# Routed experts in 47 blocks of 128 tokens with moving weights; Q and K bias and rotary halves off TensorE

**Trace summary.** One profiled execution on the slowest core, in us unless ns is written; L12 is line 12 of the kernel. 1 busy time (PEld: TensorE's weight loads), 2 busy tenths in 40 slices (PEclk: granted clock), 3 DMA queues, 4 the chain that ended last, 5 costly groups with the idle time before them and its releaser, 6 DMA issues.

```text
span 3589.3 us, 50113 instructions; the slowest of 8 cores (3527.3 to 3589.3 us)
## 1 busy us (share of the span) xinstructions
PE 3186.9 (89%) x19330; PEld 1811.4 (50%) x19330; DVE 1126.2 (31%) x1655; ACT 807.1 (22%) x1146; POOL 741.5 (21%) x786
## 2 busy tenths in 40 slices
PE   6999978899999796999999986898799999995985
PEld 3444333344344342444777755676577777772332
DVE  6222245566355330111121211121111221112676
ACT  4222255676333200000111110111111111110111
POOL 0000100000000013001333332332333333321233
PEclk9999989999999897999999998999999999997997
DMA  8487699999555864886983999899871940007876
GB/s 237 54 100 94 82 149 111 109 110 113 139 169 149 170 124 76 143 130 156 253 211 115 211 248 220 207 243 218 215 202 52 262 103 13 2 19 174 293 279 226
DMA packets 119510, 554.70 MB, mean 155 GB/s; under 512 B 45868, under 2 KB 54780, under 8 KB 72048
## 3 DMA queue, kind: packets, MB, share of 16 engines
q0 software_dynamic: 93984, 434.02, 62.6%
q1 hardware_dynamic: 25296, 117.48, 9.4%
HBM read 1013.88 MB, written 216.05 MB: 343 GB/s over the span
## 4 chain that ended last, share of the span: by engine, by line
PE 72%; DMA 16%; DVE 6%; issue 4%; ACT 1%; POOL 1%; POOLq 0%; DVEq 0%; ACTq 0%; SPq 0%
PE f_ps L1239 22%; PE f_ps L1075 12%; PE f_ps L1253 10%; PE qkv_ps L468 8%; DMA xg<-ln_scratch,gidx 7%; PE f_ps L674 4%; DMA x_scratch<-ao 4%; PE l_ps L610 3%; PE av_ps L612 3%; PE s_ps L598 3%; DMA yg<-y_scratch 2%; DVE rl L632 2%; PE d_ps L1423 2%; PE tr_ps L1217 2%; DMA ds<-sw 1%
## 5 line engine op out<-in xcount | busy, mean ns | idle before, releaser
L1239 PE MATMUL f_ps<-xT,w 128*128 128x256 bf16 x7936 | 903.1, 275 | 46.1 <-issue 37.1
L1239 PEld LDWEIGHTS f_ps<-xT,w 128*128 128x128 bf16 x7936 | 780.0, 99 | 165.1 <-issue 65.0
L1075 PE MATMUL f_ps<-qT,ring 128*128 128x512 bf16 x2048 | 453.0, 383 | 50.8 <-issue 33.8
L1253 PE MATMUL f_ps<-w,hb 128*128 128x512 bf16 x1984 | 433.7, 379 | 9.1 <-DVE ys L1288 2.3
L1301 DVE SCALAR_TENSOR_TENSOR hb<-f_ps,rbt,gt 128x256 bf16<-128x256 f32 x248 | 119.9, 484 | 890.1 <-PE f_ps L1239 778.7
L1075 PEld LDWEIGHTS f_ps<-qT,ring 128*128 128x128 bf16 x2048 | 201.1, 98 | 300.4 <-issue 65.0
L1268 ACT ACTIVATE gt<-f_ps,rbt 128x256 bf16<-128x256 f32 x248 | 118.0, 476 | 937.7 <-PE f_ps L1239 688.2
L623 ACT ACTIVATE PT<-s_ps 128x1024 bf16<-128x1024 f32 x272 | 278.6, 1025 | 162.5 <-PE s_ps L598 162.5
L1253 PEld LDWEIGHTS f_ps<-w,hb 128*128 128x128 bf16 x1984 | 191.8, 98 | 241.2 <-issue 15.4
L1423 PE MATMUL d_ps<-ds,hT 128*128 128x512 bf16 x1024 | 244.1, 394 | 58.1 <-DMA ds<-sw 41.3
L1166 POOL DMA_INDIRECT w<-rwb_scratch,widx x186 | 184.9, 994 | 518.1 <-PE f_ps L1239 438.0
(11 more groups left out here) (170 smaller groups left out, 2303.2 us busy)
## 6 DMA issues: line engine op xcount, KB each, us to landing
rwb_scratch<-rwa POOLq DMA_DIRECT2D x96, 1024.0 KB
x_t<-x SPq DMA_DIRECT2D x32, 1024.0 KB, 9.0
yg<-y_scratch POOLq DMA_DIRECT2D x16, 2048.0 KB, 14.4
ring<-sw POOLq DMA_DIRECT2D x32, 512.0 KB, 6.8
x_scratch<-ao SPq DMA_DIRECT2D x16, 1024.0 KB, 12.8
xe<-x_scratch SPq DMA_DIRECT2D x16, 1024.0 KB, 14.6
out<-o SPq DMA_DIRECT2D x16, 1024.0 KB, 4.8
wslot<-wq POOLq DMA_DIRECT2D x16, 512.0 KB, 6.8
```

The lines of the kernel that those rows point to most:

```text
L1075: m = e.matmul(self.fps[2 + G % 4], w[:, i * 128:(i + 1) * 128], self.ln2T[:, i * T + tc * 512:i * T + (tc + 1) * 512], start=(i == 0), st ...
L1239: m = e.matmul(pp[:, 0:BLK], self.w[:, r * 2048 + i * 128:r * 2048 + (i + 1) * 128], self.xT[:, x0 + i * BLK:x0 + (i + 1) * BLK], start=(i ...
L1253: m = e.matmul(pp, self.hb[:, h0 + fg * BLK + k * 128:h0 + fg * BLK + (k + 1) * 128], self.w[:, (16 + 2 * dc) * 2048 + fg * 512:(16 + 2 * ...
```

**Old kernel.**

| what | value |
|---|---|
| time, median of 3 runs | 3564.88 us (3547.04 to 3589.64) |
| the profiled execution's own time | 3590.89 us |
| span of the profiled core | 3589.3 us (cores 3527.3 to 3589.3) |
| PE busy | 3186.9 us, 89% |
| DVE, ACT, POOL busy | 1126.2, 807.1, 741.5 us |
| DMA packets | 554.70 MB |
| HBM read, written | 1013.88 MB, 216.05 MB |
| routed matmuls run | from 1713.6 to 3232 us of the span |
| chain of waits, PE | 72% of the span |
| chain of waits, DMA | 16%, of which row gather xg<-ln_scratch 7% |

**Reference program.**

```python
q = x @ Wq.T + bq; k = x @ Wk.T + bk            # x is a layer norm; 16 Q heads, 4 K/V heads of 128
rot = concatenate([-right, left], axis=-1)      # halves of a head
q = q * cos + rot * sin                         # and k alike
...
def _experts_all(x, g, gb, w1, b1, w2, b2):     # D = 2048, F = 1024
    y = gelu(einsum('bsd,edf->bsef', x, g) + gb, approximate=False)
    y = y * (einsum('bsd,edf->bsef', x, w1) + b1)
    return einsum('bsef,efd->bsed', y, w2) + b2
aff = sigmoid(einsum('bsd,de->bse', x, wa)); topk_p, topk_i = top_k(aff, 2)
routed = einsum('bsed,bse->bsd', experts(x), combine)
return x + shared + routed
```

**Patch.** Routed stage: 47 blocks of 128 slots (47 again fits any routing). The tokens are stationary in gate and up too and 512 columns of weights move; so the hidden rows come out with the token on the partition, and eight PE transposes a block turn them for the down matmul. The bias of gate and up is added by a 96-row one-hot matmul from a table of all experts (`tb`, three bf16 parts of the float32 bias, made during the shared stage). The layout of the weights in HBM is changed to suit; sizes and the bf16 copy stay. Each block has one gather and one scatter. The shared experts' weight ring has 5 slots in place of 6. Q and K: ScalarE adds the bias as it evicts, and VectorE multiplies each half from the other half's partitions; both extra matmuls go.

```diff
-BLK = 256
-TPB = BLK // 128
+BLK = 128
 NB = (2 * T - NE) // BLK + NE
 def tensor_qk(self, e):
                 for i in range(DT):
-                    e.matmul(pp, w[:, i * 128:(i + 1) * 128],
-                             self.ln1T[...], start=(i == 0), stop=False)
-                e.matmul(pp, b, self.ones[0:1, 0:512], start=False, stop=True
-                         ).then_inc(s.p_q, 1)
-                if idx >= 1:
-                    self.tensor_swap(e, idx - 1)
+                    m = e.matmul(self.qps[idx % 4], w[:, i * 128:(i + 1) * 128],
+                                 self.ln1T[...], start=(i == 0), stop=(i == DT - 1))
+                m.then_inc(s.p_q, 1)
 def scalar_qk(self, e):
...
+            e.activation(self.qtmp[:, pb * 512:(pb + 1) * 512], self.qps[idx % 4],
+                         AF.Identity, bias=self.bqk[:, oc:oc + 1]).then_inc(s.a_qa, 1)
 def vector_qk(self, e):
...
+            e.tensor_tensor(self.ropet, qa, self.ccb[:, tc * 512:(tc + 1) * 512],
                             ALU.mult).then_inc(s.v_t1, 1)
+            e.tensor_tensor(self.qsw[0:64, :], qa[64:128, :], sn[64:128, :], ALU.mult
+                            ).then_inc(s.v_t1, 1)
+            e.tensor_tensor(self.qsw[64:128, :], qa[0:64, :], sn[0:64, :], ALU.mult
+                            ).then_inc(s.v_t1, 1)
+            e.wait_ge(s.v_t1, 3 * idx + 3)
+            e.tensor_tensor(dst[:, tc * 512:(tc + 1) * 512], self.ropet, self.qsw, ALU.add
+                            ).then_inc(s.v_rp, 2)
 def gpsimd_routed(self, e):
         for b in range(NB):
-            e.indirect_dma_start(out=self.rbt[...], in_=io["rb"], ...)
             for c in range(12):
                 if c == 8 and b + 1 < NB:
                     self.gpsimd_rows(e, b + 1, last_t)
-                if b >= 1:
-                    done = 2 * c + 2 if c < 8 else 16 + (c - 7) * TPB
-                    e.wait_ge(s.p_rg, (b - 1) * GPS + done)
+                if b >= 1 and c < 8:
+                    e.wait_ge(s.p_gu, 4 * (b - 1) + c // 2 + 1)
+                elif b >= 1:
+                    e.wait_ge(s.p_d, 4 * (b - 1) + c - 7)
+def tensor_hT(self, e, b, half):
+        e.wait_ge(s.v_hm, 2 * b + half + 1)
+        e.wait_ge((s.v_ev, s.a_ev)[half], 2 * b)
+        for fg in range(4):
+            m = e.transpose(self.thp[half][:, fg * 128:(fg + 1) * 128],
+                            self.hb[:, (half * 4 + fg) * 128:(half * 4 + fg + 1) * 128],
+                            self.ident)
+        m.then_inc(s.p_th, 1)
 def tensor_routed(self, e):
         for b in range(NB):
-            for r in range(16):
-                ...
-                for i in range(DT):
-                    m = e.matmul(pp[:, 0:BLK],
-                                 self.w[:, r * 2048 + i * 128:r * 2048 + (i + 1) * 128],
-                                 self.xT[:, x0 + i * BLK:x0 + (i + 1) * BLK], ...)
+            e.wait_ge(s.v_oh, b + 1)
+            e.wait_ge(s.v_xt, 2 * (b + 1))
+            for q in range(4):
+                hf, kind = divmod(q, 2)
+                ...
+                e.matmul(self.fps[q], self.oh[:, (b % 2) * 128:(b % 2 + 1) * 128],
+                         self.tb[:, kind * 1024 + hf * 512:kind * 1024 + (hf + 1) * 512],
+                         start=True, stop=False)
+                for i in range(DT):
+                    if i % 8 == 0:
+                        e.wait_ge(self.rw_in(2 * q + i // 8), 16 * (b + 1))
+                    m = e.matmul(self.fps[q], self.xT[:, x0 + i * BLK:x0 + (i + 1) * BLK],
+                                 self.w[:, q * 8192 + i * 512:q * 8192 + (i + 1) * 512],
+                                 start=False, stop=(i == DT - 1))
+                m.then_inc(s.p_gu, 1)
+            self.tensor_hT(e, b, 0)
+            if b + 1 < NB:
+                self.tensor_xT(e, b + 1, 0)
+            self.tensor_hT(e, b, 1)
+            if b + 1 < NB:
+                self.tensor_xT(e, b + 1, 1)
+            e.wait_ge(s.v_th, 2 * b + 2)
+            for dc in range(4):
+                e.wait_ge(self.rw_in(8 + dc), 16 * (b + 1))
+                e.wait_ge((s.a_ev, s.v_ev)[dc % 2], 2 * b + dc // 2)
                 for fg in range(8):
+                    m = e.matmul(self.fps[4 + dc % 2], self.hbT[:, fg * 128:(fg + 1) * 128],
+                                 self.w[:, (8 + dc) * 4096 + fg * 512:
+                                        (8 + dc) * 4096 + (fg + 1) * 512], ...)
+                m.then_inc(s.p_d, 1)
 def vector_routed(self, e):
+                e.tensor_tensor(self.hb[:, hf * 512:(hf + 1) * 512], self.fps[2 * hf + 1],
+                                self.gt[:, hf * 512:(hf + 1) * 512], ALU.mult
+                                ).then_inc(s.v_hm, 1)
+            for hf in range(2):
...
+                e.tensor_copy(self.hbT[:, hf * 512:(hf + 1) * 512],
+                              self.thp[hf][:, 0:512]).then_inc(s.v_th, 1)
+                if b + 1 < NB:
+                    self.vector_xT(e, b + 1, hf)
 def gpsimd_final(self, e):
         for dc in range(4):
-            e.wait_ge(s.p_rg, (NB - 1) * GPS + 4 * dc + 4)
+            e.wait_ge(s.p_gu, 4 * (NB - 1) + dc + 1)
```

More of the change, by code:

```diff
@@ L59, in gu, with half @@
                                                         ).reshape(ne, 8, 128, 2048)
-    def pairs(g, u):
-        return np.concatenate([gu(g, NE)[:, 0:6], gu(u, NE)[:, 0:6]], axis=3
-                              ).reshape(ROWS_A, 4096)
+    def half(x):
+        return x.reshape(NE, 2, 8, 128, 2, 512).transpose(0, 4, 1, 3, 2, 5
+                                                          ).reshape(NE, 2, 2, 128, 4096)
     def chunks(g, u, d, ne):
@@ L74, in chunks @@
         return c.reshape(ne * 24 * 128, 2048)
[L76 to L80, removed]
-    s["sw"] = chunks(ins["L0_ffn_sg"], ins["L0_ffn_sw1"], ins["L0_ffn_sw2"], NSH)
[L83 to L88, removed]
+    g, u = half(ins["L0_ffn_rg"]), half(ins["L0_ffn_rw1"])
+    s["rwa"] = np.concatenate([g[:, 0], u[:, 0], g[:, 1]], axis=1).reshape(ROWS_A, 4096)
+    s["rw"] = np.concatenate(
+        [u[:, 1], ins["L0_ffn_rw2"].reshape(NE, 8, 128, 4, 512).transpose(0, 3, 2, 1, 4
+                                                                          ).reshape(NE, 4, 128, 4096)],
+        axis=1).reshape(ROWS_B, 4096)
+    s["sw"] = chunks(ins["L0_ffn_sg"], ins["L0_ffn_sw1"], ins["L0_ffn_sw2"], NSH)
+    s["rb"] = np.concatenate([ins["L0_ffn_rgb"], ins["L0_ffn_rb1"]], axis=1)
     s["sgb"] = np.ascontiguousarray(ins["L0_ffn_sgb"].reshape(16, 128).T)
     s["sb1"] = np.ascontiguousarray(ins["L0_ffn_sb1"].reshape(16, 128).T)
+    row = np.arange(128)[:, None] % 32
+    s["pid"] = np.where(row < 16, row, -1).astype(np.float32)
     s["b2"] = np.ascontiguousarray(np.concatenate(
@@ L111, in prep_shared @@
     s["ss"] = np.ascontiguousarray(
[L112 to L116, removed]
+        np.concatenate([sinT, -sinT], axis=0)).astype(bf)
     s["ident"] = np.eye(128, dtype=bf)
@@ L167 @@
     "tz_out", "tk_out", "tk_in", "fin_in",
-    *[f"sw_in{i}" for i in range(6)], "p_sg", "a_sg", "v_sg",
+    *[f"sw_in{i}" for i in range(5)], "p_sg", "a_sg", "v_sg",
     "h_out0", "h_out1",
-    "cv_out", *[f"rw_in{i}" for i in range(12)], "rb_in0", "rb_in1",
-    *[f"xg_in{i}" for i in range(TPB)], "p_xt", "v_xt", "p_rg", "a_rt", "v_rt",
-    *[f"y_out{i}" for i in range(3)],
+    "cv_out", *[f"rw_in{i}" for i in range(12)], "rb_in", "v_tb",
+    "xg_in", "p_xt", "v_xt", "v_oh", "p_gu", "a_ge", "v_hm", "p_th", "v_th", "p_d", "a_ev", "v_ev",
+    "y_out0", "y_out1",
     "ds_in0", "ds_in1", "ds_in2", "ds_in3", "ht_in0", "ht_in1",
@@ L300, in place @@
         self.wop = self.fps[1:5]
+        self.thp = [self.fps[5 - k].bitcast(BF16) for k in range(2)]
         drop(g1 + g2)
@@ L467, in tensor_qk @@
                 for i in range(DT):
-                    e.matmul(pp, w[:, i * 128:(i + 1) * 128],
-                             self.ln1T[:, i * T + tc * 512:i * T + (tc + 1) * 512],
-                             start=(i == 0), stop=False)
-                e.matmul(pp, b, self.ones[0:1, 0:512], start=False, stop=True
-                         ).then_inc(s.p_q, 1)
-                if idx >= 1:
-                    self.tensor_swap(e, idx - 1)
[L475 to L484, removed]
+                    m = e.matmul(self.qps[idx % 4], w[:, i * 128:(i + 1) * 128],
+                                 self.ln1T[:, i * T + tc * 512:i * T + (tc + 1) * 512],
+                                 start=(i == 0), stop=(i == DT - 1))
@@ L486, in scalar_qk @@
+                m.then_inc(s.p_q, 1)
     def scalar_qk(self, e):
         s = self.s
[L488 to L504, removed]
+        e.wait_ge(s.rope_in, 48)
@@ L506, in vector_qk @@
+        for idx in range(80):
+            pb, oc = idx % 2, idx // 4
+            e.wait_ge(s.p_q, idx + 1)
+            if idx >= 2:
+                e.wait_ge(s.v_t1, 3 * (idx - 1))
+            e.activation(self.qtmp[:, pb * 512:(pb + 1) * 512], self.qps[idx % 4],
```

(154 more changed lines are left out.)

185 lines of the change are left out of this document (54 added, 131 removed).

**After the run.** The edit saved 1.2% of the run time.

The changed kernel takes 0.9877 of the time before (95% interval 0.9837 to 0.9916): about 44 us less of some 3570, where 110 were forecast. The medians over all 20 executions of each, 3573.62 and 3582.57 us, lie closer than that. On both sides some executions are longer because the cores of one die show a lower granted clock (mildly so cores 2 and 3 of the changed kernel's profiled execution, which is why core 4 is read beside core 3); every ratio with its interval leaves such executions out.

A forecast was written before the change was run, and what follows sets the result against it. It took the routed stage as bound by TensorE where experts fill several blocks, by the weights' DMA where one; −86 routed, −55 Q and K, +30 given back, about −110, gave 3455 us, range 3390 to 3535.

The forecast's parts named there:

- 86 us saved in the routed stage: Routed stage: from about 1518 us to 1432 us, 86 less than before.
- 55 in Q and K: Q and K stage: a bias and a swap matmul go for each of 80 tiles, counted as 55 us saved.
- 30 given back: Slower restarts after stalls, and the last stage's weights, whose load starts closer to the end, cost 30 us.
- A block without waits would cost 24.5 us: Routed block: 100 matmuls, 24 transposes and about 1 us to the down matmul make 24.5 us, 1152 us for 47.
- A change of expert would cost 65 us: Routed stage: each of 15 changes takes 3.7 + 60.8, about 65 us, over two blocks: 975 us.
- 20 us of cover: Routed stage: the old expert's last block covers about 20 us of the next load, not 42.
- Experts with a single block 40: Routed stage: experts that fill only one block add 40 us to the stage's sum.
- the 1518 us of core 3: Length of the routed stage before the change, about 1518 us, from which the forecast took its saving.
- the forecast's 1432 us: Routed stage after the change: 975 for changes of expert, 417 for 17 other blocks, 40 for single-block experts.
- The case against: Routed stage: gathers queued behind eight weight chunks hold up down matmul and following load; 76 us a change, kernel about 3620 us.

**Why the prediction was right in direction and wrong in size.**

The direction of the whole held, but only through its smaller half. The forecast was 86 us saved in the routed stage, 55 in Q and K, and 30 given back. Q and K came as forecast; the routed stage saved nothing and cost a little. Its mechanism was named rightly (cheaper blocks, the same loads, less cover for them), and one term of its sum was far too small.

**Main cause of the measured outcome.** The loads of the expert weights bind the routed stage, and the change did not make them shorter. A block of 128 tokens costs 24.3 us, more than half a block of 256 (21.9), but fewer slots are padding: 47 x 24.3 = 1142 us against 31 x 43.83 = 1359. A load of about 60 us used to run under two blocks of 44 us; it now runs under two of 24, and the waits give back what the blocks save. With the weights moved for the first block alone, the changed kernel took 0.8875 of the time before and the old one 0.9578, some 251 us apart; with the loads they are 44 apart. With the routed change alone the kernel took 1.0041 of the time before, with the Q and K change alone 0.9837: the 44 us are those of Q and K.

**A block without waits would cost 24.5 us: right.** Measured 24.3 on cores 4 to 7. The 1 us allowed for the product's way to the down matmul was 1.05 in a block of core 4 in mid-expert (24.31 us, of which TensorE was busy for 23.26), and 1.3 on average with the later loads taken away.

**A change of expert would cost 65 us, from the last block's start to the new first block's end: right where the expert left behind has several blocks.** On core 4 nine such pairs of blocks take 60 to 73 us, 64.9 on average; one of them takes 24.3 + 46.9 = 71.2. That a load starts only when the old block has finished the first quarter of its gate and up matmuls, and that 20 us of cover would be left, held: in that pair DMA was busy for 0.82 of the old block's 24.3 us. The Trainium skill's page "DMA: Bandwidth & Descriptors", section "Rules for kernel authors", advises to issue a DMA early, compute, and wait for it late. In this kernel the single copy of the weights in SBUF leaves no earlier moment, and the trace shows what stays uncovered: the new expert's first block takes 46.9 us at DMA share 1.00.

**"Experts with a single block 40": the step that failed.** Behind an expert with one block there is no full block to cover the next load, so by the forecast's own figures such a change costs 60.8 − 24.5 = 36 us beyond the blocks' own time and any other 65 − 49 = 16: 20 more for each such expert, and 40 us are two of them. The trace of the kernel before tells how many experts fit into 256 tokens, but not how many fit into 128, and I took two without a row for it. Worked out from the reference on its own input, by counting the tokens that the router sends to each expert, the profiled core has seven (109, 81, 96, 63, 88, 107 and 75 tokens), and the eight cores four to nine. Five more at 20 us are 100 us: the stage would have come out at 1532 us, 14 longer than before, and the whole at about 11 us less than before. With the routed change alone the stage took 1524 us on that core.

Core 4 shows the price of each kind: behind a single-block expert the next one's first block took 45 to 61 us, 54.6 on average, which is 30.3 beyond its own 24.3; the other changes cost 64.9 − 48.6 = 16.3. Six of the one kind and nine of the other make 328 us; with the first block, which waits 17.6 us for the first load, that is 346 of the 350 us by which the stage's 1492 exceed 47 x 24.3. The 17.6 us stood in no term of the forecast; the old first block waited 4.4.

**The length of the old stage: read on one core, where it was long.** The forecast took the saving from the 1518 us of core 3, where a block that touches no change of expert takes 45.7 us. On core 4 it takes 43.8, and the old stage takes 1475 us, 43 less. So on core 4, where the stage grew by 17 us in place of shrinking by 86, 103 us were missed. These 43, four single-block experts too few (4 x 14 = 56 us at the measured prices) and the first block's 17.6 add up to 117, and smaller terms the other way take back 14.

**30 us given back by slower restarts and by a later load for the last stage: not seen as such.** Between the last routed matmul and the first of the last stage core 4 spends 17.8 us, 19.2 before. As to the clock, on core 4 the granted clock over the stage fell from 0.97 to 0.90, and the two matmul groups were busy for some 100 us more than with the loads taken away (714.4 + 407.1 against 671.5 + 329.0, where 95 matmuls lack a record, some 21 us). That lies in blocks in which DMA is the limit: the blocks of that core that touch no change of expert still took 24.3 to 24.4 us on average. On core 3 of the profiled execution these too were longer, 27.1 us on average over 22 of them and 57 us in sum beyond the 24.5 forecast. With the 100 us of the single-block experts these bring the forecast's 1432 us to 1589, and 1592 were measured; so close a match is luck, as the first block's 17.6 us and cheaper changes behind single blocks, which cancel, are in neither.

**Taking bias and exchange of halves off TensorE would save 55 us: right.** The matmuls of that stage ran 52 us shorter (328.5 to 276.4), and by ratio the change alone brought 58 us, with 34 to 83 in its interval. VectorE's four operations, about 34 us each over 80 tiles, fit below 276 us of matmuls.

**The case against, that a row gather queued behind the weights holds up the down matmul and makes a change cost 76 us: it fell.** The transposes waited 84.4 us for gathers before and not at all after, on core 4. The block waits for the last float32 pieces, on which the down matmul stood for 156.8 us. The time that this case gave, about 3620 us, missed too.

**What to carry to other kernels.**

Shortening a block of compute shortens the cover of whatever is loaded under it: price a load per change of data, not per block, and count the blocks for which there is a change. For routed experts that takes the tokens of each expert on the slowest core; with many experts below one block, the stage's time nears the number of experts times the load, whatever TensorE does (here five blocks in a row at 54 to 61 us, whose own time is 24.3). Here the next step is in bytes read, not in matmuls: with all pieces read as bf16 the same kernel took 3299.9 us, some 225 less, though the making of that copy of the other half is not in that time.

**What the runs showed of the hardware.**

**The page's figure of HBM bytes read counts rows that are never moved.** With the weights loaded for block 0 alone, DMA packets carried 365.53 MB in place of 554.18, and the figure stayed at 1308.10 MB. With pieces 6 to 11 taken from bf16 it fell to 1012.41, by 295.7 MB, which is 47 blocks x 6 pieces x 128 rows x 8192 bytes saved, all blocks counted, where only 16 blocks load. From the page of the changed kernel with weights for block 0 alone:

```profile
DMA packets 141863, 365.53 MB, mean 113 GB/s; under 512 B 91740, under 2 KB 100188, under 8 KB 117440
...
HBM read 1308.10 MB, written 200.32 MB: 466 GB/s over the span
```

So the rise from 1013.88 to 1308.10 MB that the change shows is no traffic. A row out of bounds still costs a packet of under 512 B: there were 68700 of these with the loads and 91740 without, and the difference is 15 loads x 12 pieces x 128 rows. GpSimd pays 1 us for each of the 12 issues of a block, but the empty blocks run with DMA share 0.04.

**On some cores TensorE pauses longer between the parts of a block, and in the new block the clock falls in such pauses.** With the changed kernel's weights moved for block 0 alone, the 45 quiet blocks of core 1 (those without a load) took 26.4 us on average, with granted clocks down to 0.89 in some, where cores 4 to 7 held 24.3. Two neighbouring blocks of core 1 (busy times, clock, DMA share, rate), then the second in three parts:

```profile
2350.07:2374.39 24.32, 23.27 (x126) 11.12 (x125) 4.91 (x9) 2.39 (x4) 13.89 (x14) 1.00 0.12 27
2374.39:2405.87 31.48, 25.70 (x126) 11.71 (x125) 5.10 (x9) 2.39 (x4) 13.99 (x15) 0.89 0.17 51
...
2374.39:2394.44 20.05, 16.13 (x92) 7.89 (x90) 3.19 (x5) 1.19 (x2) 10.05 (x11) 1.00 0.16 53
2394.44:2401.27 6.83, 4.96 (x12) 1.75 (x13) 1.22 (x3) 0.60 (x1) 1.62 (x2) 0.50 0.28 77
2401.27:2405.87 4.60, 4.60 (x23) 2.06 (x22) 0.69 (x1) 0.60 (x1) 2.33 (x3) 1.00 0.04 4
```

TensorE's two waits for VectorE in each (start, length of the matmuls, then in brackets the idle time before them):

```profile
2365.90 0.38 PE L1191 MATMUL f_ps<-s_ident,hb 128*128 128x128 bf16 x4 [0.52 <-DVE hb L1267]
2367.26 7.07 PE L1234 MATMUL f_ps<-w,hbT 128*128 128x512 bf16 x32 [0.53 <-DVE hbT L1274]
...
2392.10 0.38 PE L1191 MATMUL f_ps<-s_ident,hb 128*128 128x128 bf16 x4 [2.40 <-DVE hb L1267]
2396.31 9.50 PE L1234 MATMUL f_ps<-w,hbT 128*128 128x512 bf16 x32 [3.38 <-DVE hbT L1274]
```

The second block lost 7.2 us with the same work and nearly idle DMA. The waits came first: they were 4.7 us longer. Within the second of them the clock fell from its upper level (2.4 GHz) to its lower one (1.2 GHz, granted 0.50) for 6.8 us, and TensorE was busy 2.4 us longer. Over the 45 quiet blocks of core 1 TensorE sat idle for 101 us, against 58 on core 4, and the lowered clock took another 43 us: together 87 of the 93 us that they lost. Each of the 18 falls of the clock in this core's quiet blocks stands in such a pause of TensorE or right behind one (1.4 to 3.9 us long). Not all pauses are waits for VectorE; before some the profile shows nothing that TensorE waited for. The old block had pauses of that second kind too, but there the clock stayed: in the kernel before, quiet blocks of core 3 took 45.7 us, not 43.8, at clock 1.00. Nor does the new block show it everywhere: with the routed change alone the quiet blocks of all eight cores took 24.4 to 24.5 us on average, while with all pieces in bf16 those of core 3 took about 26. What causes the pauses, and why they are a matter of the core and the execution, was not tried and stays open.
